# A two-layer fusion block with another order of its first phase: mixer steps side by side and by halves of the heads, other orders of loads and tasks

### What does this kernel compute?

```python
h = L0_tok(log_dt, Lambda, x, 1024)            # "mixer": 128 rows x 1024 positions, see below
h = concatenate([h, txt], axis=1)              # txt: 77 rows of 1024 for each sample
h = h + L0_attn(layernorm(h), weight, mask)    # "projection0": weight times a mask of 32x32 blocks
h = h + L0_ffn(layernorm(h), ...)              # int8-like quantised gate, up and down products
h = h + L1_attn(layernorm(h), mask, weight, bias)   # "projection2": again a block-masked weight
h = h + L1_ffn(layernorm(h), ...)              # weights in 4-bit codes times absmax, hidden 2752, LoRA

def L0_tok(log_dt, Lambda, W, L):              # dt = exp(log_dt), all complex
    P_max = dt_Lambda * (gt0 * (L - 1)); dt_Lambda_neg = dt_Lambda * (1 - 2 * gt0)
    num = exp(dt_Lambda_neg) - 1; den = exp(dt_Lambda_neg * L) - 1
    Wc = Wc * num * reciprocal(den * Lam)
    K = einsum('chn,hnl->chl', Wc, exp(dt_Lambda[..., None] * pos - P_max[..., None]))
    return K.real

block_mask = mask.reshape(nb, 32, kb, 32).sum(axis=(1, 3)) > 0     # one switch for each block
w_masked = weight * repeat(block_mask)
```

### What does the change do?

The order of tasks is new on every engine. The tasks of the mixer no longer wait for one another one by one: `link` takes several instructions that don't depend on each other, and the angles, sines, exponentials and left factors are made for one half of the heads at a time. The switches of layer 1's mask have memory of their own, which the mixer doesn't share. GpSimd masks 3 chunks of layer 1 where it masked 5, VectorE 5 where it masked 3. The text rows and the first mask are loaded ahead of the tables; the load of the first FFN's weights waits for the last weight chunk of layer 0; the constants are copied to 128 rows on the host, so that they are loaded as plain rows. The hidden units of the last FFN are spread over its steps in another rhythm. Lines of PLACE that aren't shown here are changed in the same way.

```diff
-OFF_POOL = 5
+OFF_POOL = 3
...
-    "mixer": (54, 114, 194, 222, 262, 298, 342, 452),
+    "mixer": (39, 73, 158, 259, 396, 575),
-    "sum_mask": (94, 138, 218, 258, 298, 410, 427, 443, 676, 702, 722, 735, 748, 843, 856, 869),
+    "sum_mask": (173, 188, 201, 240, 275, 290, 303, 337, 540, 619, 631, 646, 660, 690, 764, 784),
-    "moments0": (94, 148, 580, 785),
+    "moments0": (122, 140, 483, 815),
-    "mask_first": (168, 182, 369, 382, 426, 439, 531, 544),
+    "mask_first": (217, 233, 245, 288, 303, 344, 356, 368),
-    "projection0": (440, 475, 568, 603, 652, 690, 762, 797, 832, 894, 982, 1017, 1052),
+    "projection0": (246, 302, 362, 398, 471, 563, 599, 645, 716, 885, 921, 957, 992),
-    "take_tables": (532,),
+    "take_tables": (257,),
-    "load_ffn": (368,),
+    "load_ffn": (354,),
-    "mixer_half": (531, 725),
+    "mixer_half": (435, 767),
-    "add_projection0": (639, 690, 867, 1087),
+    "add_projection0": (434, 509, 753, 1029),
-    "mask_right": (957, 970, 1012),
+    "mask_right": (925, 1072, 1084, 1097, 1109),
-    "mask_off": (962, 1027, 1048, 1068, 1089),
+    "mask_off": (899, 937, 1011),
-    "switch": (952,),
+    "switch": (849,),
-    "gate_and_up": (934, 1101, 1168, 1313),
+    "gate_and_up": (681, 803, 1121, 1283),
-    "projection2": (1416, 1451, 1486, 1535, 1609, 1647, 1692, 1747, 1782, 1827, 1872, 1907, 1942),
+    "projection2": (1050, 1086, 1157, 1193, 1403, 1495, 1530, 1576, 1622, 1658, 1694, 1730, 1765),
-    "add_projection2": (1574, 1702, 1826, 1977),
+    "add_projection2": (1250, 1452, 1659, 1802),
-    "copy_right": (2031,),
+    "copy_right": (1891,),
...
+        if k == KC:
+            nc.sync.wait_ge(masked[0], KC)
         if k >= KC:
             nc.sync.wait_ge(summed, k + 1)
-        nc.sync.dma_start(chunk(k), io[f"aw{k // KC}"][k % KC]).then_inc(w_loaded[min(k, KC)], 16)
+        nc.sync.dma_start(chunk(k), io[f"aw{k // KC}"][k % KC]).then_inc(w_loaded[k % KC], 16)
...
+        if k == 0:
+            nc.scalar.wait_ge(tables, 16 * 4)
...
-        nc.gpsimd.wait_ge(w_loaded[KC], 16 * KC)
+        nc.gpsimd.wait_ge(w_loaded[k], 16 * 2)
         wv = chunk(KC + k).rearrange("p (g i) -> p g i", i=BW)
         nc.gpsimd.tensor_tensor(wv, wv, on[:, k].unsqueeze(2).to_broadcast([P, NG, BW]), ALU.mult).then_inc(masked[1], 1)
...
-    def link(ins):
-
-        links[0] += 1
-        ins.then_inc(chain, 1)
+    def link(*side_by_side):
+
+        for ins in side_by_side:
+            links[0] += 1
+            ins.then_inc(chain, 1)
         v.wait_ge(chain, links[0])
...
+    def load_w():
         for half in range(2):
             nc.sync.dma_start(w[NST * half:NST * (half + 1)], io["xw"][:]).then_inc(w_loaded, 16)
...
+    def step_sizes():
+
+        v.wait_ge(loaded, 16 * 4)
+        link(clamped(fl(ldt)), v.tensor_scalar(gt[:, 0:1], lam[:, 0:1], 0.0, None, ALU.is_gt))
+        link(scaled(0), v.scalar_tensor_tensor(out=pb, in0=gt[:, 0:1].to_broadcast([P, NB]), scalar=-float(NB - 1),
+                                               in1=cst[:, 4 + NA:4 + NA + NB], op0=ALU.mult, op1=ALU.add))
+        link(power(0), v.scalar_tensor_tensor(out=pa, in0=gt[:, 0:1].to_broadcast([P, NA]), scalar=-float((NA - 1) * NB),
+                                              in1=cst[:, 4:4 + NA], op0=ALU.mult, op1=ALU.add))
+        link(rest_high(0), v.tensor_scalar(gt[:, 1:2], gt[:, 0:1], -2.0, 1.0, ALU.mult, ALU.add))
+        link(rest(0))
+        link(first_term(0), two_to(0))
...
+        link(clamped(fl(nr)), v.tensor_scalar(nt[:, 2:4], nt[:, 0:2], 0.5, None, ALU.mult))
+        link(scaled(0), v.tensor_scalar(turns_, fl(nt), MAGIC, None, ALU.add))
+        link(power(0), v.tensor_scalar(whole_, turns_, MAGIC, None, ALU.subtract))
+        link(rest_high(0), v.tensor_tensor(fl(nt), fl(nt), whole_, ALU.subtract))
+        link(rest(0), v.tensor_tensor(by_head(yx), *of_blocks))
+        link(first_term(0), two_to(0), v.tensor_tensor(by_head(yy), *of_blocks))
+        link(term(7), whole(kx, yx, 0))
+        link(term(6), whole(ky, yy, 1))
+        link(term(5), lowered(kx))
...
+    def position_angles(half):
+
+        y, k = (a[:, heads(half)].rearrange("p h b -> p (h b)") for a in (y2, k2))
+        v.wait_ge(turned_by, half + 1)
+        v.tensor_scalar(k, y, MAGIC, MAGIC, ALU.add, ALU.subtract).then_inc(angle_rounded, 1)
+        v.wait_ge(angle_rounded, half + 1)
+        v.tensor_tensor(y, y, k, ALU.subtract).then_inc(angle2, 1)
...
-        link(v.tensor_tensor(tmp, xr, xr, ALU.mult))
-        link(v.tensor_tensor(mg, xi, xi, ALU.mult))
...
+        link(v.tensor_tensor(tmp, xr, xr, ALU.mult), v.tensor_tensor(mg, xi, xi, ALU.mult),
+             v.tensor_tensor(fr, cr[:, 0], xr, ALU.mult), v.tensor_tensor(fi, ci[:, 0], xr, ALU.mult))
...
+    def left_factors(half):
+        def do():
+            if half == 0:
+                v.wait_ge(xy_ready, 1)
+                v.wait_ge(uv_ready, 1)
+                v.wait_ge(m1_empty, 1)
+            v.wait_ge(e2_made, half + 1)
...
+        switches = unpack["pool"][:, 8 * D + 32:9 * D]
...
-        prep = masked_weight_tasks(nc, early, io, ones_blocks, own_group, w_attn, masks, qgT.rearrange("p k n -> p (k n)").bitcast(F32), unpack["pool"][:, 4 * D:4 * D + KC * D // 32],
+        prep = masked_weight_tasks(nc, carve(switches), io, ones_blocks, own_group, tables, w_attn, masks, qgT.rearrange("p k n -> p (k n)").bitcast(F32), unpack["pool"][:, 4 * D:4 * D + KC * D // 32],
...
             mix["load"]()
-            for dst, src in ((ident32, "ident"), (ones_blocks, "ones_blocks"), (own_group, "own_group"), (offs, "nf4_offs")):
-                nc.sync.dma_start(dst[:], io[src][:]).then_inc(tables, 16)
             nc.sync.dma_start(hs[:, 0:TXT_TILES], io["txt"].rearrange("(t p) n -> p t n", p=P)).then_inc(txt_loaded, 16)
-            for k in range(KC):
+            prep["load_mask"](0)
+            load_constants(tables, (ident32, "ident"), (ones_blocks, "ones_blocks"), (own_group, "own_group"), (offs, "nf4_offs"))
+            prep["load_weight"](0)
+            mix["load_w"]()
+            for k in range(1, KC):
                 prep["load_mask"](k)
                 prep["load_weight"](k)
             load_constants(smooth_consts, (ig, "ig"), (iu, "iu"))
             load_constants(inner_consts, (sg, "sg"), (su, "su"), (ii, "ii"))
-            sp.wait_ge(ffn_loaded, 16 * 2)
+            sp.wait_ge(gate_loaded, 16)
             for k in range(KC, 2 * KC):
                 prep["load_mask"](k)
             for k in range(KC, 2 * KC):
...
+            load_lora()
+            sp.wait_ge(prep["masked"][1], OFF_POOL)
+            sp.wait_ge(prep["masked_right"], KC - OFF_POOL)
             unpack["load_absmax"](0)
-            load_lora()
...
+                pool.wait_ge(prep["w_loaded"][KC - 1], 16)
+                G.dma_start(wg, io["wg"].rearrange("(k p) n -> p k n", p=P)).then_inc(gate_loaded, 16)
+                G.dma_start(wu, io["wu"].rearrange("(k p) n -> p k n", p=P)).then_inc(up_loaded, 16)
...
-                    pe.wait_ge(ffn_loaded, 16 * 2)
-                for half, (x, w) in enumerate(((qgT, wg), (quT, wu))):
+                for half, (x, w, arrived) in enumerate(((qgT, wg, gate_loaded), (quT, wu, up_loaded))):
+                    if t == 0:
+                        pe.wait_ge(arrived, 16)
...
-            return u + u // 5 + (2 if u < LATE_HIDDEN else 1)
+            return u + 2 + u // 6 if u < LATE_HIDDEN else u + 1 + u // 5
...
+    def rows_alike(row):
+
+        return np.broadcast_to(row, (P, row.shape[0])).copy()
...
+        "ab1": rows_alike(A["L1_attn_bias"]),
```

More of the change, by code:

```diff
@@ new lines @@
+    "mixer": (39, 73, 158, 259, 396, 575),
+    "position_turns": (78, 109),
+    "moments0": (122, 140, 483, 815),
+    "block_sines": (141,),
+    "inverse_root0": (141, 158, 502, 834),
+    "normalise0": (161, 228, 512, 844),
+    "sum_mask": (173, 188, 201, 240, 275, 290, 303, 337, 540, 619, 631, 646, 660, 690, 764, 784),
+    "turn_rows0": (174, 287, 524, 856),
+    "position_angles": (181, 199),
+    "spread_sum": (186, 223, 226, 253, 288, 316, 318, 350, 644, 673, 675, 678, 776, 779, 781, 828),
@@ new lines @@
+    "sum_blocks": (190, 227, 232, 282, 297, 338, 342, 357, 843),
+    "copy_rows0": (214, 377, 553, 868),
+    "mask_first": (217, 233, 245, 288, 303, 344, 356, 368),
+    "projection0": (246, 302, 362, 398, 471, 563, 599, 645, 716, 885, 921, 957, 992),
+    "position_sines": (255, 265),
+    "take_tables": (257,),
+    "block_exps": (321,),
+    "block_factors": (338,),
+    "position_exps": (352, 386),
+    "load_ffn": (354,),
+    "right_factors": (384, 465),
+    "add_projection0": (434, 509, 753, 1029),
@@ new lines @@
+    "mixer_half": (435, 767),
+    "moments1": (447, 527, 783, 1042),
+    "take_rows": (473, 805),
+    "inverse_root1": (477, 554, 802, 1061),
+    "normalise_ffn": (486, 563, 831, 1070),
+    "smooth": (510, 620, 843, 1146),
+    "amax_and_scales": (544, 659, 876, 1178),
```

(163 more changed lines are left out.)

167 lines of the change are left out of this document (22 added, 145 removed).

### What does the profiler show before the change?

How to read it: one execution, slowest core, us unless ns; L and a number is a source line. 1 busy time by engine, 2 the same in 40 slices (tenths; PEclk the granted TensorE clock), 3 DMA queues, 4 the chain that set the end, 5 groups by cost and what they waited for, 6 DMA issues and landing times.

```text
span 462.8 us, 4990 instructions; the slowest of 8 cores (459.7 to 462.8 us)
## 1 busy us (share of the span) xinstructions
PE 405.1 (88%) x1718; PEld 216.8 (47%) x1718; DVE 343.2 (74%) x495; ACT 294.1 (64%) x358; POOL 185.4 (40%) x125
## 2 busy tenths in 40 slices
PE   0212999998589999989999999999999999999996
PEld 0211556554244554454555555555545555555553
DVE  2699946395878799459999999867999999950000
ACT  0599238864644645139899999777999888820000
POOL 3110004469678275302445555434555444550000
PEclk9999999999979999999999999999999999999999
DMA  6999999696400103019999999997999999300000
GB/s 125 315 295 280 202 277 315 201 248 176 130 1 0 47 1 93 0 42 239 190 194 203 229 207 224 225 240 190 226 210 207 221 238 233 94 20 0 18 20 18
DMA packets 25882, 73.97 MB, mean 160 GB/s; under 512 B 4208, under 2 KB 7792, under 8 KB 25856
## 3 DMA queue, kind: packets, MB, share of 16 engines
q1 hardware_dynamic: 23248, 70.50, 62.0%
q0 software_dynamic: 2608, 3.15, 4.5%
HBM read 75.10 MB, written 1.68 MB: 166 GB/s over the span
## 4 chain that ended last, share of the span: by engine, by line
PE 46%; DVE 8%; ACT 1%; issue 0%; DVEq 0%; ACTq 0%
PE acc L1498 26%; PE acc L1452 18%; DVE nf_work L342 5%; DVE w_attn L342 1%; PE acc L1474 1%; ACT nf_work L328 1%; DVE nf_lb L1398 1%; PE acc L1464 0%; DVE un_pool L342 0%; PE acc L1481 0%; DVE nf_o L1415 0%; DVE nf_z L1405 0%; ACT nf_x L1376 0%; ACT nf_lb L1353 0%; DVE nf_z L1408 0%
## 5 line engine op out<-in xcount | busy, mean ns | idle before, releaser
L328 ACT ACTIVATE nf_work<-nf_work,offs 128x1024 f32<-128x1024 f32 (+1 forms) x129 | 130.1, 1058 | 10.8 <-DVE nf_work L342 9.6
L342 DVE SCALAR_TENSOR_TENSOR nf_work<-nf_codes,nf_work 128x1024 f32<-128x1024 int32 (+1 forms) x114 | 126.9, 1171 | 0.2 <-ACT nf_work L328 0.2
L1452 PE MATMUL acc<-w_gu,w_attn 128*128 128x410 f32 x240 | 85.4, 511 | 0.0
L1452 PEld LDWEIGHTS acc<-w_gu,w_attn 128*128 128x128 f32 x240 | 44.6, 189 | 36.4 <-issue 36.4
L1498 PE MATMUL acc<-nf_x,un_pool 128*128 128x410 f32 x176 | 61.5, 508 | 0.0
L1498 PE MATMUL acc<-nf_x,w_attn 128*128 128x410 f32 x176 | 61.0, 507 | 0.0
L363 POOL TENSOR_TENSOR w_attn<-w_attn,un_pool 128x1024 f32<-128x1024 f32 x16 | 37.7, 2359 | 53.8 <-DVE w_attn L342 53.8
L1193 PE MATMUL ly_pO<-w_attn,ly_xnt 128*128 128x512 f32 x128 | 56.9, 596 | 0.3 <-ACT ly_xnt L988 0.3
L1498 PEld LDWEIGHTS acc<-nf_x,un_pool 128*128 128x128 f32 x176 | 33.2, 190 | 28.0 <-issue 27.2
L1498 PEld LDWEIGHTS acc<-nf_x,w_attn 128*128 128x128 f32 x176 | 33.4, 190 | 27.3 <-issue 27.3
L1051 POOL TENSOR_TENSOR ly_mv<-ly_mv,ly_mhalf 128x1 f32<-128x1 f32 x16 | 11.7, 729 | 82.0 <-DVE ly_mv L830 82.0
(11 more groups left out here) (205 smaller groups left out, 579.2 us busy)
## 6 DMA issues: line engine op xcount, KB each, us to landing
nf_codes<-in_codes SPq DMA_DIRECT2D x30, 512.0 KB, 9.9
un_pool<-in_absmax SPq DMA_DIRECT2D x48, 256.0 KB, 10.7
w_attn<-in_am SPq DMA_DIRECT2D x16, 512.0 KB, 12.4
w_attn<-in_aw SPq DMA_DIRECT2D x16, 512.0 KB, 10.5
nf_absmax<-in_absmax SPq DMA_DIRECT2D x28, 256.0 KB, 10.8
w_attn<-in_codes SPq DMA_DIRECT2D x6, 512.0 KB, 7.4
nf_codes<-in_codes SPq DMA_DIRECT2D x8, 384.0 KB, 9.1
un_pool<-in_absmax SPq DMA_DIRECT2D x10, 192.0 KB, 8.2
```

What stands on the lines that cost most here:

```text
L328: nc.scalar.activation(work[:, 0:n], (codes if i == 0 else work)[:, 0:n], ACT.Prelu, scale=scale, bias=offs[:, i:i + 1], alpha=leak).then_ ...
L342: nc.vector.scalar_tensor_tensor(out=(slots[u % len(slots)] if last else work)[:, 0:n], in0=codes[:, 0:n], scalar=offset, in1=work[:, 0:n] ...
L1452: last = mm(y, w[:, k * P:(k + 1) * P], xt[:, k], start=(k == 0 and (not odd or u == 1)), stop=(k == KC - 1 and odd))
```

### How fast was the old version?

| | before |
|---|---|
| median of 3 runs (lowest to highest) | 467.43 us (465.99 to 469.54) |
| the profiled execution, its time | 464.72 us |
| its span on the slowest core | 462.8 us (cores 459.7 to 462.8) |
| TensorE (PE) busy | 405.1 us, 88% of the span |
| VectorE (DVE) busy | 343.2 us, 74% |
| ScalarE (ACT) busy | 294.1 us, 64% |
| GpSimd (POOL) busy | 185.4 us, 40% |
| TensorE busy in 0 to 50 us | 10.75 us |
| TensorE busy in 200 to 460 us | 254.64 us |
| HBM read | 75.10 MB |

### Did it help?

Run time went down by 1.4%.

| | before | after |
|---|---|---|
| median | 467.9 us (465.99 to 469.54, 4 runs) | 461.72 us (461.44 to 462.19, 4 runs) |
| ratio, 95% interval | | 0.9864 (0.983 to 0.9898) |
| profiled execution: span of the slowest core | 462.8 us | 459.9 us |
| spans of the cores | 459.7 to 462.8 us | 455.0 to 459.9 us |
| TensorE busy, the same 1718 matmuls | 405.1 us | 408.3 us |

The change makes the kernel 1.4% faster (1.0% to 1.7%). On a second chip the same kernel took 459.74 us against 467.29 us, ratio 0.9838 (0.98 to 0.9876).

A forecast was written before the change was run, and what follows sets the result against it. TensorE, nearly always busy from 46 us, was taken as the bound, with loads limiting its earlier start. 14 us of filled idle plus 4 us saved less 6 us of new waits gave 12 us: 455 us, range 448 to 463 us.

The forecast's parts named there:

- 14 us in the forecast: Start of the kernel: TensorE does most of the text tiles' projections in time that was idle, counted as 14 us.
- the new waits, put at 6 us: Mixer's first half behind the text tiles, and layer 1's weights wanted earlier: 6 us set against the gain.
- 4 us saved from 110 to 140 us: TensorE, 8.9 us idle and 0.77 clock there: an earlier second layer saves perhaps 4 us.
- its case in which the kernel is slower: Layer 1's masks and weights arrive no earlier, strict queues stop, VectorE has two products more: 472 us; slower by over 1%, 0.04.
- something to be won back: TensorE from 110 to 140 us: the 0.77 clock counted, with 8.9 us idle, toward perhaps 4 us saved.
- VectorE was to be through 11 us earlier: VectorE, layer 0: mixer steps fill 7.3 us idle, about 30 steps lose mutual waits for 4 us more; about 11 us earlier.
- the last load of layer 0 land near 35 to 38 us: Text and layer 0's masks and weights, 9.4 MB at 319 GB/s, take 30 us; last chunk near 35 to 38 us.

### Why was the prediction right in its direction and wrong in its size?

The forecast was 455 us (448 to 463 us), 12 us faster; measured were 461.72 us, 6.2 us faster. Direction and range held, the size did not: TensorE's work did move into its idle start, but most of the time that this freed came back as new waits behind it.

**The main cause of the gain, forecast and shown.** The first attention projection of the text rows now starts at 27.0 us instead of 46.4 us, since its masks, its rows and its products stand ahead of the mixer in the strict queues. TensorE's idle time in the first 50 us fell from 39.25 to 26.75 us, 12.5 us against 14 us in the forecast. With this start alone held back to 39.8 us, the changed kernel took 462.6 and 463.9 us instead of 459.7 us, so 13 us of start are worth about 3.5 of the 7.5 us that the change brought on that chip. Another 1.2 us is, by the traces, a wait of the last FFN that stood on all 8 cores before and on none after; no run isolates it. The rest, some 3 us, was not isolated either.

**The step that failed: the new waits, put at 6 us.** The forecast was 14 us of work moved into idle time, plus 4 us saved from 110 to 140 us, less 6 us of new waits. The 4 us were about right (8.9 us of idle became 3.9 us). But TensorE's idle time from 50 to 200 us grew by 8.0 us on the slowest core (9.0 us in the median of the 8 cores), where the forecast had 2 us net: with the 5.0 us saved, the new waits are 13 us and not 6 us. On the slowest core the same matmuls were also busy 3.2 us longer. The start was moved by 19 us, and it gave time only to the text rows; the mixer's rows, which come last, gained little. Tile 2's projection began at 66.0 us instead of 71.3 us, tile 3's quantised rows were turned at 137.5 us instead of 127.0 us, and its first FFN ended at 161.4 us instead of 158.1 us. Three things on that chain had no price of their own in the forecast:

- *A load in a strict queue.* ScalarE stood 4.6 us at the sum of layer 1's first mask, whose load is issued only once the gate weights are there, with the rows of tile 2 behind it. The sum of the forecast looked for waits of layer 1's data at its weights; its case in which the kernel is slower named the masks too. With this sum moved behind the copy of the rows, TensorE's idle time ahead of tile 2's projection was 1.2 us on every core (1.2 to 6.6 us unedited), and the kernel took 458.5 us. That is 1.2 us less than the unedited kernel on another chip, and about 1.4 us by an estimate that shares out the 4.2 us of this edit and the next together so that they differ by 1.5 us, as they do alone; executions of one kernel differ by as much.
- *Two more products on VectorE.* This is the largest of the three that a run shows. The forecast named them only in the case where the kernel is slower, and gave them no price of their own. Four of the five took 8.51 us in a row, where one takes 1.21 us alone, with tile 3's quantisation behind them. The view of their line (shortest, median and longest in ns) and the timeline of POOL after, which shows what ran beside them:

```profile
L449 DVE TENSOR_TENSOR w_attn<-w_attn,un_pool x5: 1211/1219/3164, 105.5 to 123.5; 128x1024 f32<-128x1024 f32 x5
```

```profile
119.36 3.12 POOL L1087 TENSOR_TENSOR ly_xsg<-ly_xb,ly_ig 128x1024 f32<-128x1024 bf16 x1 [1.35 <-ACT ly_xb L1020]
122.43 3.12 POOL L1088 TENSOR_TENSOR ly_xsu<-ly_xb,ly_iu 128x1024 f32<-128x1024 bf16 x1
```

  Each of these two takes 2.14 us when VectorE does none of these products. Two of VectorE's four took 1.2 us, the other two, begun while GpSimd was at work, about 3.1 us. Four times 1.21 us and two times 2.14 us are 9.1 us of work, done in 8.5 us: the two engines hardly overlapped. With two of VectorE's products given back to GpSimd, GpSimd's two took 3.1 and 2.1 us, TensorE waited 1.60 us instead of 3.1 us for tile 3's quantised rows, and the kernel took 457.0 us instead of 459.7 us (the unedited kernel, on another chip), about 2.9 us faster by the same estimate. The Trainium skill, SBUF — State Buffer, section "Who interferes with whom", says that a VectorE tensor_tensor with both inputs in SBUF contends with GpSimd's reads; the trace agrees, with 2.13 us in the mean against 1.21 us.
- *The clock behind the longer waits.* After 5.6 us of idle the granted clock was 0.50 from 64 to 68 us, the lower of its two levels (1.2 of 2.4 GHz), and 16 matmuls of tile 2 took 8.86 us; after 1.2 us of idle they took 7.11 us, and after 6.45 us 10.04 us. That is 1.8 to 2.9 us on top of the wait. The Trainium skill, TensorE: Matmul & The Clock Gate, section "Why this matters for your kernels", advises against idle gaps between bursts of matmuls for this reason; these traces agree for the waits of 5.6 and 6.45 us. It did not follow every wait: with the mixer's steps apart, 3.01 us of idle ahead of the same 16 matmuls left them at 7.11 us. Over the whole span the slower stretches, net of those of before, are 3.2 us of longer busy time on the slowest core (408.3 against 405.1 us; 405.5 us with the mask's sum later and the products split as before), but only 1.5 us in the median of the 8 cores (406.5 against 405.0 us), and none in that of the changed kernel's trace on the second chip (405.0 us). So for the whole kernel this is small. The forecast had used the clock only as something to be won back.

With the mask's sum later and the products split as before, the kernel took 455.5 us against 459.7 us on the same chip, 4.2 us of the 6 us that were missing: they lay in large part in these two places of the order. That this meets the 455 us of the forecast is in part luck, since its terms had other sizes.

**A step that was right in its terms and irrelevant.** VectorE was to be through 11 us earlier, 4 us of it from steps that no longer wait for one another. It was 14.8 us earlier. But with every one of these steps waiting again, the first projection began at 30.9 us instead of 26.7 us and the kernel took 459.9 us, no more than the unedited one can tell (459.7 us on another chip): tile 2's projection started at 63.0 us in the one and at 62.8 us in the other.

**The loads.** The forecast had the last load of layer 0 land near 35 to 38 us. ScalarE waited 3.5 us for the seventh of the eight masks, to 36.5 us, and summed the eighth from 39.6 us without a wait, so nothing speaks against the estimate. In the case where the kernel is slower, 472 us without a sum behind it, layer 1's masks and weights hold up the strict queues. The weights didn't: VectorE and GpSimd began on them at 105.5 and 101.5 us without a wait for a load. The first mask did, for 4.6 us, but that only took back part of the gain.

### What carries over to other kernels?

When work is pulled forward into idle time, ask which chain it belongs to: 13 us of earlier start for the text rows gave about 3.5 us, since the mixer's rows behind them hardly moved. In queues that run strictly in order, look for every task that waits for a load and stands ahead of work that is ready and on the chain. Price products of two SBUF operands on VectorE beside GpSimd's at the sum of both (9.1 us of work took 8.5 us here), and allow for 1.8 to 2.9 us more behind a wait of some 6 us on TensorE. Before a single wait is blamed, compare all cores: the slowest one is often another from run to run.

### What did the runs show of the hardware that was not expected?

- VectorE's product of two SBUF operands (128x1024 f32) took 1.21 us alone and up to 3.16 us (2.13 us in the mean of four) beside GpSimd's products, which went from 2.14 to 3.12 us: the two nearly took turns.
- TensorE's idle of 6.45 us was followed by a granted clock of 0.50 from 60 to 68 us, and 16 matmuls of 128x512 f32 took 10.04 instead of 7.11 us.
- In the middle of 64 small matmuls of one tile TensorE stood for 0.86 to 3.15 us (the slowest cores of the seven traces of the changed kernel and its edits) with nothing that the profile shows as a cause, at a DMA share of 0.95 to 1.16 in the gap. In the medians of the 8 cores it is 2.5 and 2.1 us in the unedited kernel, 2.7 us with the mask's sum later and 2.7 us with both edits, so it did not clearly grow when the wait behind it was taken away. Its cause is open.
